# Eight table loads move from SyncE's DMA queue to ScalarE's

### Which function is being tuned?

```python
e = jnp.stack([tbl_f[ids[:, f]] for f in range(32)], axis=1)   # 512 x 32 x 64
xi, xj = e[:, idx_i, :], e[:, idx_j, :]                         # 496 pairs
z = jnp.sum(jnp.einsum('bpd,pde->bpe', xi, W) * xj, axis=-1)    # W: 496 x 64 x 64
h = jnp.concatenate([z, dense_ctx], axis=1)
h = jnp.maximum(h @ W_top1 + b_top1, 0.0)
h = jnp.maximum(h @ W_top2 + b_top2, 0.0)
y = h @ W_top3
```

### Which lines change?

The loop over the eight tables leaves SP's program and stands at the head of ACT's, before ACT's first waits. The transfers, their targets and the semaphores that they raise are the same.

```diff
         @block.sync
         def _(sp):
             sp.dma_start(hot_ids[:], a["hot_ids"]).then_inc(hot_ids_loaded, 16)
             sp.dma_start(ids[:], a["ids"].rearrange("(t p) f -> p t f", p=P)).then_inc(ids_loaded, 16)
-            for i, f in enumerate(HOT_FIELDS):
-                sp.dma_start(hot_tables[i], a[f"tbl_{f}"].rearrange("(p k) d -> p k d", k=HOT_PER)
-                             ).then_inc(tables_loaded[i // 2], 16)
             for k, g in enumerate(W_ORDER):
                 if k >= 10:
                     sp.wait_ge(rows_loaded[0][GATHERS[0][min((k - 10) // 2 + 1, HOT_FROM - 1)]], 32)
                 sp.dma_start(w[:, g, :, :], a["pair_w"][g]).then_inc(w_loaded[g], 16)
...
         @block.scalar
         def _(act):
+            for i, f in enumerate(HOT_FIELDS):
+                act.dma_start(hot_tables[i], a[f"tbl_{f}"].rearrange("(p k) d -> p k d", k=HOT_PER)
+                             ).then_inc(tables_loaded[i // 2], 16)
             act.wait_ge(sums_zero, 1)
             act.wait_ge(hot_made, len(HOT_FIELDS))
             for part in range(PARTS):
```

### Where does the old version spend its time?

The page is one execution under the profiler, slowest core; times in us unless marked ns, Lnnn a source line. Parts: engine busy times, 40 slices in busy tenths (PEclk is TensorE's granted clock), DMA queues, the critical chain, the costliest instruction groups (busy, mean ns, idle before and its releaser), DMA issues.

```text
span 370.5 us, 6700 instructions
## 1 busy us (share of the span) xinstructions
PE 235.0 (63%) x2084; PEld 150.0 (40%) x2084; DVE 191.8 (52%) x256; ACT 175.2 (47%) x1669; POOL 143.2 (39%) x181
## 2 busy tenths in 40 slices
PE   3042111139799986200699995200699999999996
PEld 3041000027466642000377752100456665656666
DVE  6600000005999971000689991000479999998872
ACT  0000000005998860000699981000679969999930
POOL 5777777700000057774000027777000202584060
PEclk9555555558999997555599998555599999999999
DMA  3799921102200001111000001111000000000000
GB/s 85 195 262 326 333 81 26 27 4 99 74 4 2 1 16 27 26 25 21 3 3 0 3 7 28 25 28 25 5 1 2 3 2 1 4 1 2 1 3 2
DMA packets 10953, 16.49 MB, mean 44 GB/s; under 512 B 3627, under 2 KB 3630, under 8 KB 10790
## 3 DMA queue, kind: packets, MB, share of 16 engines
q1 hardware_dynamic: 7078, 12.12, 10.5%
q0 software_dynamic: 3840, 3.94, 5.7%
HBM read 16.05 MB, written 0.00 MB: 43 GB/s over the span
## 4 chain that ended last, share of the span: by engine, by line
PE 52%; issue 25%; another core or an unknown queue 11%; DVE 6%; DMA 4%; SPq 1%; DVEq 0%
PE left L565 16%; PE left L575 14%; PE zsum L589 7%; PE left L548 5%; PE left L612 4%; DMA w<-tbl_dram 4%; DVE prod_col L458 2%; PE left L623 2%; DVE prod_act L436 2%; PE zsum L602 1%; PE left L556 1%; DVE prod_col L454 1%; DVE xt L419 1%; DVE prod_dve L436 1%
## 5 line engine op out<-in xcount | busy, mean ns | idle before, releaser
L383 ACT ACTIVATE prod_act<-prod_act 128x64 f32<-128x64 f32 x832 | 171.5, 574 | 90.5 <-DVE prod_act L436 54.3
L344 POOL DMA_INDIRECT rows<-tbl_dram,ids x120 | 113.4, 945 | 144.2 <-DVE prod_dve L436 59.3
L383 ACT ACTIVATION_READ_ACCUMULATOR prod_act<-prod_act 128x1 f32 x832 | 168.0, 485 | 0.5 <-issue 0.4
L436 DVE TENSOR_TENSOR prod_act<-left,rows 128x1024 f32<-128x1024 f32 x52 | 63.1, 1220 | 89.0 <-remote 76.7
L565 PE MATMUL left<-w,xt 64*128 64x512 f32 x276 | 78.8, 644 | 30.3 <-DVE prod_act L436 27.5
L575 PE MATMUL left<-xt,w 64*128 64x128 f32 x944 | 68.7, 286 | 32.7 <-issue 32.2
L575 PEld LDWEIGHTS left<-xt,w 64*128 64x128 f32 x944 | 62.3, 193 | 50.7 <-issue 40.0
L458 DVE TENSOR_TENSOR prod_col<-left,xt 128x768 f32<-128x768 f32 (+3 forms) x75 | 64.0, 874 | 5.0 <-remote 3.3
L357 POOL TENSOR_TENSOR prod_pool<-prod_pool 128x512 f32<-128x512 f32 (+4 forms) x45 | 27.3, 606 | 69.6 <-DVE prod_pool L436 66.8
L565 PEld LDWEIGHTS left<-w,xt 64*128 64x128 f32 x276 | 24.6, 194 | 57.3 <-DVE prod_act L436 30.6
L548 PE MATMUL left<-prod_col,w 125*64 125x128 f32 x64 | 12.5, 410 | 52.5 <-issue 45.9
(11 more groups left out here) (38 smaller groups left out, 104.6 us busy)
## 6 DMA issues: line engine op xcount, KB each, us to landing
w<-pair_w_dram SPq DMA_DIRECT2D x32, 256.0 KB
rows<-tbl_dram,ids POOLq DMA_INDIRECT x120
w<-w_top_dram SPq DMA_DIRECT2D x1, 1024.0 KB, 4.8
z<-tbl_dram SPq DMA_DIRECT2D x4, 250.0 KB
w<-tbl_dram SPq DMA_DIRECT2D x4, 250.0 KB
w<-w_top_dram SPq DMA_DIRECT2D x1, 512.0 KB, 5.6
dense<-dense_t_dram SPq DMA_DIRECT2D x16, 2.0 KB
ids<-ids_dram SPq DMA_DIRECT2D x1, 64.0 KB, 2.1
```

The costliest lines, as they stand in the source:

```text
L344: pool.indirect_dma_start(out=rows[:, part % ROW_BUFS, n, h, :], out_offset=None, in_=a[f"tbl_{f}"], in_offset=bass.IndirectOffsetOnAxis(a ...
L383: op = act.activation(p, p, ACT.Copy, accum_out=acc[:, k:k + 1])
L436: dve.tensor_tensor(out.rearrange("p (h j) d -> p h (j d)", h=2), slot(item).rearrange("p (h j) -> p h j", h=2), other.unsqueeze(1).to_bro ...
```

### How long did it take before?

| What | Before |
|---|---|
| Median of three runs | 371.76 us |
| Profiled execution, its own time | 372.38 us |
| Span of the profiled execution | 370.5 us |
| Busy: PE, DVE, ACT, POOL | 63%, 52%, 47%, 39% |
| Mean granted TensorE clock | 0.788 |
| Chain that ended last | PE 52%, issue 25%, unknown queue 11%, DVE 6%, DMA 4% |
| Bytes moved by hardware queue and by gathers | 12.12 MB, 3.94 MB |

### What was predicted before the run?

The prediction took the kernel, where the change acts, to be bound by POOL's gathers and their effect on PE, not by the tables. Later ids added 2.0 us: 371.8 + 2.0 = 373.8 us, range 370.6 to 377.5 us.

### Faster or slower?

The kernel now needs 2.0% more time.

The kernel with the change takes 379.08 us against 371.78 us for the kernel before, medians of eight runs each: 7.3 us more, a ratio of 1.0195 with a 95% interval of 1.0182 to 1.0209. It is slower, and 379.08 us lies above the predicted range of 370.6 to 377.5 us.

What follows compares the result with a forecast made beforehand.

Steps and rivals of the forecast that it cites:

- The first gather block sets when the real work begins: POOL's gathers from 3.60 us: all 56, the crawl's end and everything after move with the ids' landing, 2.0 us later.
- later tables vanish inside the crawl: PE's look-ups: tables later by several microseconds vanish in the crawl; together with W earlier, worth 0 to 0.5 us.
- an earlier W vanishes in it too: PE's look-ups: W earlier by several microseconds vanishes in the crawl; together with later tables, worth 0 to 0.5 us.
- the delay of the ids: Ids load issued at 1.20 us: its packets take turns with table packets, landing 2 us later (0 to 5).
- The crawl lasts as long as POOL issues gathers: PE's look-ups: single 0.37 us matmuls, 2.42 us before each, while POOL issues gathers from 3.60 to 73.34 us.
- The rival: Crawl is PE short of instructions; two shorter queues return part of 50 us, end 362 us; faster by over 0.5%: 0.13.

### Why the prediction missed its range though the path was the right one

The main cause of the slowdown: the eight table loads, on a queue of their own, no longer stand behind the small load of the ids but beside it, and the ids take 9.9 us to land in place of 2.1 us. POOL's 56 unhindered gathers, which need nothing but the ids, begin at 11.38 us in place of 3.60 us, and the kernel ends 7.3 us later (379.08 us against 371.78 us). With ACT made to wait for the ids before it begins the tables, and all else as changed, the ratio to the kernel before is 1.0000 (0.9984 to 1.0016).

- "The first gather block sets when the real work begins" held, and nearly one for one. Five kernels, by how much later the first gather starts than in the trace of the kernel before (3.60 us), and how much more they take than that kernel on the same chip:

| Kernel | First gather, us later | Time, us more |
|---|---|---|
| tables on ACT's queue, begun after the ids | -0.1 | 0.1 |
| one queue, eight blocks of W ahead of the tables | 0.5 | 0.1 |
| tables on ACT's queue, W begun after the ids | 5.6 | 5.0 |
| the change | 7.8 | 7.3 |
| one queue, ids behind five tables | 10.7 | 10.4 |

- That later tables vanish inside the crawl (the stretch in which PE's look-up matmuls of 0.37 us come some 2.8 us apart while POOL issues gathers) held, far beyond what the change asked of it. With eight blocks of W ahead of the tables on one queue the look-ups start 4.6 us later and the time stays (374.37 us against 374.3 us); with the tables begun after the ids they start 16.5 us later, and it stays too (374.44 us). That an earlier W vanishes in it too did not hold beside the tables: where SP held W back until the ids were in, the delay of the ids was 5.6 us and the loss 5.0 us, in place of 7.8 and 7.3 us.
- "The crawl lasts as long as POOL issues gathers" held for its end, not for its start. The last of the 56 gathers ends at 73.34 us before and 81.29 us after; PE's look-up matmuls come up to 2.80 us apart until 2 to 3 us later, then closer and closer (0.70 us at the end), and at full pace from 82.09 us and 89.21 us, 8 to 9 us after it. With the second part's 32 gathers held back until the look-ups were taken, the last of the first 24 ends at 33.4 us and the look-ups run at full pace from 37.4 us. The start does not follow the gathers: they are issued from 3.60 us on, and yet the first 46 of 128 look-up matmuls run back to back, in two groups at 19.77 and 26.98 us. In every kernel here 44 to 53 do so before the crawl, whether the look-ups start at 18 or at 36 us. This fits the late tables costing nothing, as the crawl takes what is left of the look-ups and ends with the gathers. By what means the gathers slow PE was not settled: in the kernel before, the DMA share was 1.04 at 35 to 40 us and 0.16 at 50 to 60 us, at the same pace of PE, and from 41 to 80 us no packet of an instruction queue moved.
- The rival, in which two shorter queues ease the crawl and the kernel ends at 362 us, did not come about: the waits of PE at the look-ups that nothing ended are 48.1 us before and 41.6 us after, but PE's waits for tables and rows grew from 11.9 to 23.3 us, and the end moved with the gathers.
- The step that failed is a size: the delay of the ids, put at 2 us (0 to 5) and measured at 7.8 us. It was worked out as a cost times a count: 0.36 us for a 2 KB table packet on one engine, and 5 to 10 such packets that the ids' packets take turns with. Both are wrong. The cost came from 90 GB/s spread over 16 engines, in a stretch in which the DMA share was only 0.35. With W held back, and so nearly nothing but tables in flight, the share was 0.34 at 123 GB/s: about five engines carry the tables, and a packet takes one of them some 0.083 us (an estimate, 2 KB at a fifth of 123 GB/s). The count on one engine was some 75 and not 5 to 10: 367 table packets (0.73 MB, nearly three tables) had gone through by 11.2 us in the changed kernel, when the ids were in, and 386 (0.77 MB) by 9.0 us where W was held back, each time on about five engines. Three tables of 0.256 MB take 6.2 us at 123 GB/s, an estimate from those rows, and the delay without W was 5.6 us. With W in flight as well the tables went slower (0.22 MB from 6 to 9 us in place of 0.35 MB), and the delay was 7.8 us for about the same three tables.
- How the ids wait, where W was held back: they go as 512 packets of 128 B. Of the packets of SP's queue up to 9 us, 507 had gone by 5.0 us. The last 165, about five sixteenths of the ids, went after it beside the tables, and from 5.5 to 8 us one for one: 140 of them and 143 of the tables. But 168 table packets had gone ahead of them by 5.3 us. Why the ids' turn on those engines began only then, though they were issued at 1.21 us, stays open.

The Trainium skill, "DMA: Bandwidth & Descriptors", section "Why a DMA increments its semaphore by 16 and not by 1", says that a load issued by SP or ACT uses the largest number of engines up to 16 that divides the slowest dimension of both its sides, which is 5 for 125 rows and 16 for 128. By that rule, the ids have shares on all 16 engines and land only when those on the tables' five are through. The trace agrees: the share was 0.34, the tables' queue carried 1,040 packets, 130 for each table of 125 rows and so five more than it has rows, and the last five sixteenths of the ids went beside the tables. The same page, section "Queues, rings and completion order", says that each engine takes turns between queues by whole packets of typically 9 to 17 descriptors, not by single ones. The trace does not agree: with W held back, each tenth of a microsecond from 6.0 to 7.0 us had 5 to 7 table rows of 2 KB and 5 to 7 pieces of the ids of 128 B, while nine table rows in a turn would keep an engine for some 0.75 us (an estimate from the 0.083 us above). So it was one for one in that stretch: the 32 packets of the ids on each of the five engines (160 over 5) took turns with as many table packets, each 16 times their size, and the rest of the delay is the table packets that had gone ahead.

### What carries over to other kernels?

Before a load is moved to a second queue, look for the small load that stood ahead of it on the first: one queue gave it a head start that two queues take away, and if a chain of work hangs on it, its landing is the price. Here one wait on the issuing engine (ACT begins the tables when the ids are in) gives the two queues without the loss, but without a gain either, as nothing that they hasten was on the path. And a load can sit on few of the DMA engines, as these tables of 125 rows sit on about five: read the DMA share in a stretch in which it is nearly alone, and take its rate per engine, not over sixteen, when it shares them with something urgent.

### What did the runs show of the hardware that was not expected?

- The small loads are hit out of proportion: 64 KB of ids, 2.1 us where the tables stood behind them, took 7.7 us beside tables and 9.9 us beside tables and W; 4 KB of `hot_ids`, issued at 0.74 us, took 3.7 us in place of 1.7 us.
- Loads that keep few engines busy hold back what stands behind them on their queue: in the kernel before, with the tables at the head of SP's queue, the engines were 0.45 busy at 140 to 150 GB/s from 6 to 12 us; with tables and W on two queues they were 1.07 to 1.08 busy at 259 to 280 GB/s. Stretches of the kernel before, and then of the kernel after (length; busy PE, PEld, DVE, ACT, POOL; clock; DMA share; GB/s):

```profile
6.00:9.00 3.00, 1.34 (x7) 1.10 (x6) 3.00 (x3) 0.00 (x0) 2.14 (x3) 1.00 0.45 140
9.00:12.00 3.00, 0.00 (x0) 0.00 (x0) 3.00 (x4) 0.00 (x0) 2.39 (x3) 0.76 0.45 150
```

```profile
6.00:9.00 3.00, 2.49 (x12) 2.19 (x11) 2.10 (x2) 0.00 (x0) 0.00 (x0) 1.00 1.08 259
9.00:12.00 3.00, 0.00 (x0) 0.00 (x0) 3.00 (x4) 0.00 (x0) 0.62 (x1) 1.00 1.07 280
```

- The granted clock of the first 80 us was 1.00 (2.4 GHz) in the profiled execution after, against 0.57 on average before (mostly the 1.2 GHz level), and that bought nothing to be seen: PE had only 16 to 17 us of work in them, and two other executions of the changed kernel, with a mean clock of 0.787 and 0.892 over the whole span, spanned 377.4 and 377.5 us.
- Holding the second part's gathers back until the look-ups had been taken made the kernel before 1.2% faster (370.62 us against 374.3 us), though it delays every one of the 32 gathers by more than 10 us.
